# Eight-core two-layer transformer kernel: maxima copied between a pair's exponentials, alphas and last maxima of the first attention rearranged

### Which function is being tuned?

```python
x = x + _L0_attn_ref(_layernorm(x), Wqkv, Wproj, lambdas)       # "a0": causal, 32 score heads of 8, softmax
x = x + _L0_xattn_ref(_layernorm(x), ctx_768, ...)              # "c0": 16 heads, 512 keys, softmax; clip and NaN guard
x = x + _L0_ffn_ref(_layernorm(x), w1, b1, w2, b2)              # "f1": weights replaced by alpha * sign(w)
x = x + _L1_attn_ref(_layernorm(x), Wq, Wk, Wv, Wo)             # "a1": hyperbolic attention, 16 heads
x = x + _L1_xattn_ref(_layernorm(x), ctx_768, ...)              # "c1": 16 heads, 512 keys, softmax, then an MLP
x = x + _L1_ffn_ref(_layernorm(x), w_gate, w_up, w_down)        # "f2": silu(gate) * up

def _binarize(w):
    alpha = mean(abs(w), axis=1, keepdims=True)
    return alpha * sign(w)

attn = einsum('bhqd,bhkd->bhqk', q, k) * scale                  # c0 and c1
attn = softmax(clip(attn, -10000, 10000), axis=-1)
x = einsum('bhqk,bhkd->bqhd', attn, v)
```

### What does the change do?

In the cross attentions `c.lead` goes from 3 to 4, so that ScalarE's copy of a pair's maxima comes between the two exponentials of the pair ahead instead of behind both, and the flag's VectorE work comes behind the last fill. Part of the grams move into c0's fills, and GpSimd makes the binary weights behind all the splits of maxima. In the first attention the alphas (column sums of |w|) are computed in the tail; queries of the second 128 tokens are turned 128 tokens at a time; the maxima of the last unit no longer go through a DMA but are added by matmuls with a 0/1 table. One exponential-to-square-root table load is placed ahead of the tail of a1.

```diff
-GRAMS = (8, 47)
-NORM_WARM = dict(f1=5, a1=10, c1=8, f2=8)
+GRAMS = (0, 33, 4)
+NORM_WARM = dict(f1=5, a1=10, c1=8, f2=6)
...
-           + [("k", 1, 0), ("k", 1, 1)] + [("q", u, i) for u in (2, 3) for i in range(4)])
+           + [("k", 1, 0), ("k", 1, 1)] + [("q1", 1, i) for i in range(8)])
...
-    c.lead = 6 if kind == "causal" else 3
+    c.lead = 6 if kind == "causal" else 4
...
-            turns.append((first + c.key_tiles + (3.5 if g == c.groups - 2 else 0), g))
+            turns.append((first + c.key_tiles + (1.5 if g == c.groups - 2 else 0), g))
...
-    at += [(key, ("turns", g)) for g, key in enumerate((-2.0, -1.0, 1.9, 3.9)) if c.kind == "hyper"]
+    at += [(key, ("turns", g)) for g, key in enumerate((-2.0, -1.0, 1.9, 2.0003)) if c.kind == "hyper"]
...
-    at += [(c.unit_fills * (u + 1) - 0.5, ("split", u)) for u in range(c.units if not c.pool_splits else 0)]
+    at += [(c.unit_fills * (u + 1) - (0.5 if u < 3 else 0.99), ("split", u)) for u in range(c.units if not c.pool_splits else 0)]
...  TensorE, queries of the second tile and the 0/1 table in scores()
+                elif what == "q1":
+                    for c in range(4):
+                        last = nc.tensor.matmul(o[:, c * P:(c + 1) * P], nat[:, i, 4 * part + c, :], identb[:, :],
+                                                start=True, stop=True)
...
+                    picked = [pick[:, 2 * (h % c.unit_heads) + qt:2 * (h % c.unit_heads) + qt + 1].broadcast_to([P, P])
+                              for qt in range(TILES)] if t >= 3 * c.unit_steps else []
+                    for qt, x in enumerate(picked):
+                        nc.tensor.matmul(o[:, qt * P:(qt + 1) * P], x, m_last[:, :], start=False, stop=False, skip_group_check=True)
...
+                    if picked:
+                        nc.tensor.matmul(o[:, S:S + P], picked[1], m_last[:, :], start=False, stop=False, skip_group_check=True)
...  TensorE, attention_pe and tail_pe
-                        if k == "a0" and i in (6, 12, 18):
-                            pe.wait_ge(A["order_late"], 17 * r + {6: 7, 12: 13, 18: 17}[i])
+                        if k == "a0" and i in (6, 12):
+                            pe.wait_ge(A["order_late"], 17 * r + {6: 7, 12: 17}[i])
...
-                        if k in ("c0", "c1") and r == 0 and i < c.unit_fills + c.lead:
+                        if k == "c0" and r == 0:
+                            grams_pe(GRAMS[0] + GRAMS[1] + GRAMS[2] * i, GRAMS[2])
+                        if k == "c1" and i < c.unit_fills + c.lead:
...
-                        if k == "a0" and r == 0 and i in (9, 11, 13):
-                            alphas_pe((i - 9) // 2, f0 + c.fills)
...
+                if k == "a0" and r == 0:
+                    alphas_pe(0, c.fills)
                 pe.wait_ge(A["o_add"] if k == "a0" else A["o_nrm"], counts(k, r + 1)[2])
...
                 if k == "a0" and r == 0:
-                    pe.wait_ge(ld["weights"], 16 * 3)
-                    grams_pe(0, GRAMS[0])
+                    alphas_pe(1, c.fills)
...
                     last.then_inc(T["mm2"], 1)
+                    if r == 0:
+                        alphas_pe(2, c.fills)
...  ScalarE
-                if k == "c0" and r == 0:
-                    act.wait_ge(flag_of["gram"], 1)
-                    nc.scalar.activation(diag[:, :, :].rearrange("p a n -> p (a n)"), bank(6)[:, 0:S], ACT.Copy)\
-                        .then_inc(flag_of["gram"], 1)
...
                     if what == "maxima":
+                        if k == "c0" and r == 0 and i == 1:
+                            act.wait_ge(flag_of["gram"], 1)
+                            nc.scalar.activation(diag[:, :, :].rearrange("p a n -> p (a n)"), bank(6)[:, 0:S], ACT.Copy)\
+                                .then_inc(flag_of["gram"], 1)
...
-                        if k == "a0" and r == 0 and i == c.steps - 1:
-                            act.wait_ge(prep["alpha"], 1)
-                            nc.scalar.activation(alpha[:, 0:FH1], bank(4), ACT.Copy, scale=1.0 / D).then_inc(prep["alpha_ev"], 1)
...
+            def alphas_act():
+                act.wait_ge(prep["alpha"], 1)
+                nc.scalar.activation(alpha[:, 0:FH1], bank(4), ACT.Copy, scale=1.0 / D).then_inc(prep["alpha_ev"], 1)
+                nc.scalar.activation(alpha[:, FH1:FH1 + D], bank(5)[:, 0:D], ACT.Copy, scale=1.0 / FH1).then_inc(prep["alpha_ev"], 1)
...
             tail_act("a0")
+            alphas_act()
             norm_act("c0")
...
             attention_act("a1")
+            nc.scalar.activation(eps_col[:, 3:4], eps_col[:, 0:1], ACT.Sqrt)
             tail_act("a1")
...  VectorE
-                        if k == "c0" and i == 20:
+                        if k == "c0" and i == c.fills - 1:
                             flag_dve()
...
-                        nc.vector.tensor_copy(m_rows[0:NPART * n, i, :], bank(7)[0:NPART * n, S:S + P]).then_inc(A["m_ev"], 1)
+                        o = m_rows[0:NPART * n, i, :] if i < 3 else m_last[0:NPART * n, :]
+                        nc.vector.tensor_copy(o, bank(7)[0:NPART * n, S:S + P]).then_inc(A["m_ev"], 1)
...  GpSimd
-                    if k == "c0" and 1 <= u <= 4:
-                        binary_weights(u - 1)
...
             split_maxima("c0")
+            for i in range(2 * FH1 // PIECE):
+                binary_weights(i)
```

More of the change, by code:

```diff
@@ L234, in build_program @@
         m_rest = sb("m_rest", [P, 2, 16])
-        m_rows = sb("m_rows", [STACK, 4, P], BF16)
+        m_rows, m_last, pick = sb("m_rows", [STACK, 3, P], BF16), sb("m_last", [P, P], BF16), sb("pick", [P, 16], BF16)
         bn = sb("bn", [P, TILES, 6])
@@ L304, in build_program @@
         ld = sems("ld", "x a0 const second weights late check")
-        ini = sems("ini", "eps ones identb masks values keys rows zeros fresh")
+        ini = sems("ini", "eps ones identb masks pick values keys rows zeros fresh")
         NORM = "own mv sd xn tp xT"
@@ L318, in build_program @@
         ATT_MAX = " s_mm s_max m_split m_tp m_ev"
-        ROWS_IN = " row0 row1 row2 row3"
+        ROWS_IN = " row0 row1 row2"
         late_att = sems("late", ATT + ATT_MAX)
@@ L428, in batch_tile @@
             what, i, _ = BATCHES[b]
-            return i if what == "k" else i // 2
+            return i // 2 if what == "q" else i
         def highs_a0(r):
@@ L447, in batch_move @@
             dst = qs[0:64, :].rearrange("p (g c t) -> p c g t", c=32, t=4)
+            if what == "q1":
+                return dst[:, 4 * part:4 * part + 4, 32:64], src.rearrange("p (c g t) -> p c g t", c=4, t=4)
             return dst[:, 8 * part:8 * part + 8, 16 * i:16 * i + 16], src.rearrange("p (c g t) -> p c g t", c=8, t=4)
@@ L653, in attention_pe @@
                 f0, t0, g0, u0 = counts(k, r)
-                row = [A[f"row{u}"] for u in range(4)] if k == "a0" else []
+                row = [A[f"row{u}"] for u in range(3)] if k == "a0" else []
                 if k == "a0":
@@ L678, in attention_pe @@
                         score_fill(k, i, P if r == 0 else STACK).then_inc(A["s_mm"], 1)
-                        if k in ("c0", "c1") and r == 0 and i < c.unit_fills + c.lead:
+                        if k == "c0" and r == 0:
+                            grams_pe(GRAMS[0] + GRAMS[1] + GRAMS[2] * i, GRAMS[2])
+                        if k == "c1" and i < c.unit_fills + c.lead:
                             for _ in range(3):
-                                nc.tensor.matmul(bank(7)[:, 0:S], identb[:, :], mask_qk[:, 0:2, :].rearrange("p a b -> p (a b)"),
+                                nc.tensor.matmul(bank(6)[:, 0:S], identb[:, :], mask_qk[:, 0:2, :].rearrange("p a b -> p (a b)"),
                                                  start=True, stop=True)
@@ L713, in attention_pe @@
                             pe.wait_ge(A["m_ev"], m0 + i // 2 + 1)
-                        if k == "a0" and i % c.unit_steps == 0:
+                        if k == "a0" and i == 3 * c.unit_steps:
+                            pe.wait_ge(A["m_ev"], u0 + c.units)
+                            pe.wait_ge(ini["pick"], 2)
+                        elif k == "a0" and i % c.unit_steps == 0:
                             pe.wait_ge(row[i // c.unit_steps], 16 * (r + 1 + c.before["maxed"]))
@@ L943, in _ @@
             project_query("c0")
-            grams_pe(*GRAMS)
+            grams_pe(*GRAMS[:2])
             stacks_pe("c0")
@@ L1112, in attention_act @@
                             nc.scalar.activation(bin_t[:, 1, n:n + FH1], f1w[:, n:n + FH1], ACT.Abs).then_inc(prep["abs"], 1)
-                        if k == "a0" and r == 0 and i == c.steps - 1:
-                            act.wait_ge(prep["alpha"], 1)
-                            nc.scalar.activation(alpha[:, 0:FH1], bank(4), ACT.Copy, scale=1.0 / D).then_inc(prep["alpha_ev"], 1)
-                            nc.scalar.activation(alpha[:, FH1:FH1 + D], bank(5)[:, 0:D], ACT.Copy, scale=1.0 / FH1)\
```

(8 more changed lines are left out.)

### Where does the old version spend its time?

How to read it: one execution, slowest core, us unless ns; L and a number is a source line. 1 busy time by engine, 2 the same in 40 slices (tenths; PEclk the granted TensorE clock), 3 DMA queues, 4 the chain that set the end, 5 groups by cost and what they waited for, 6 DMA issues and landing times.

```text
span 219.3 us, 3997 instructions; the slowest of 8 cores (216.8 to 219.3 us)
## 1 busy us (share of the span) xinstructions
PE 178.6 (81%) x1501; PEld 103.5 (47%) x1501; DVE 119.1 (54%) x325; ACT 131.3 (60%) x206; POOL 80.8 (37%) x191
## 2 busy tenths in 40 slices
PE   7998998989679888598649977795559898987894
PEld 2475666758468433234235754333135444333653
DVE  0457897743553977854114557751666977731132
ACT  7576686557454677166355578883827476664441
POOL 7038887169930488311004001849300221210000
PEclk9999999999988999889966999999758999999579
DMA  6801000149937000000000000029100000000000
GB/s 143 253 23 12 8 1 7 48 95 224 230 82 205 0 3 0 0 3 0 7 7 3 0 0 1 0 75 134 10 0 3 1 0 1 3 0 3 0 0 24
DMA packets 7350, 8.84 MB, mean 40 GB/s; under 512 B 3452, under 2 KB 5116, under 8 KB 7324
## 3 DMA queue, kind: packets, MB, share of 16 engines
q1 hardware_dynamic: 6188, 5.76, 10.9%
q0 software_dynamic: 992, 2.36, 5.2%
q10 hardware_dynamic: 144, 0.39, 0.7%
HBM read 7.48 MB, written 0.98 MB: 39 GB/s over the span
## 4 chain that ended last, share of the span: by engine, by line
PE 61%; ACT 17%; DVE 16%; issue 5%; DVEq 0%
ACT probs L1107 10%; PE ps L647 9%; PE ps L610 7%; PE ps L583 4%; PE ps L931 4%; PE ps L469 3%; PE ps L753 3%; ACT qc L1098 2%; PE ps L793 2%; PE ps L876 2%; PE ps L682 2%; PE ps L799 2%; PE ps L598 2%; PE ps L621 2%; PE ps L527 1%
## 5 line engine op out<-in xcount | busy, mean ns | idle before, releaser
L1107 ACT ACTIVATE probs<-ps 128x1024 f32<-128x1024 f32 (+1 forms) x48 | 45.2, 952 | 28.8 <-PE ps L610 19.8
L1353 DVE TENSOR_REDUCE mx<-ps 128x1 f32<-128x512 f32 x64 | 40.5, 684 | 16.6 <-PE ps L583 16.6
L583 PE MATMUL ps<-ks_c,qc 128*128 128x512 bf16 x64 | 22.9, 394 | 3.7 <-DVE mx L1353 2.8
L610 PE MATMUL ps<-qc,ks_c 128*128 128x256 bf16 x128 | 19.8, 278 | 5.4 <-ACT qc L1098 5.4
L392 POOL CAST nat<-mx 128x4 bf16<-128x4 f32 x16 | 3.2, 201 | 51.9 <-DVE mx L1353 51.7
L647 PE MATMUL ps<-probs,v_c 128*32 128x256 f32 x256 | 19.7, 398 | 1.1 <-ACT probs L1107 1.1
L1369 DVE RECIPROCAL rden<-ps 128x8 f32<-128x8 f32 x20 | 4.1, 207 | 27.1 <-PE ps L753 27.0
L610 PEld LDWEIGHTS ps<-qc,ks_c 128*128 128x128 bf16 x128 | 11.2, 99 | 15.5 <-ACT qc L1098 8.6
L469 PE MATMUL ps<-mask_qk,identb 128*128 128x512 bf16 x55 | 17.8, 485 | 0.0
L1360 DVE TENSOR_REDUCE mx<-ps 128x2 f32<-128x512 f32 x16 | 11.0, 687 | 3.2 <-PE ps L600 2.4
L583 PEld LDWEIGHTS ps<-ks_c,qc 128*128 128x128 bf16 x64 | 5.6, 97 | 14.7 <-DVE mx L1353 12.1
(11 more groups left out here) (282 smaller groups left out, 393.9 us busy)
## 6 DMA issues: line engine op xcount, KB each, us to landing
chk<-ctx_all SPq DMA_DIRECT2D x1, 1344.0 KB, 17.1
ks_c<-parts_k_c POOLq DMA_DIRECT2D x8, 128.0 KB, 4.6
chk<-x_all SPq DMA_DIRECT2D x1, 1024.0 KB, 11.1
parts_k_c<-parts_ck POOLq DMA_DIRECT2D x2, 384.0 KB, 3.5
f2w<-w_f SPq DMA_DIRECT2D x1, 576.0 KB, 5.6
f1w<-w_f SPq DMA_DIRECT2D x1, 512.0 KB, 7.5
ks_c<-parts_k_c POOLq DMA_DIRECT2D x8, 64.0 KB, 6.0
wa<-w_a ACTq DMA_DIRECT2D x1, 384.0 KB, 5.8
```

The lines of the kernel that those rows point to most:

```text
L583: return nc.tensor.matmul(o, pair_of(h)[base:base + n, qt * P:(qt + 1) * P], k_stack[k][base:base + n, h * SC:(h + 1) * SC], start=True, s ...
L610: last = nc.tensor.matmul(flat[:, kt * S:(kt + 1) * S], kk[:, t * SC + kt * P:t * SC + (kt + 1) * P], pair_of(t), start=True, stop=True)
L1107: nc.scalar.activation(o[:, :, 0:n], slot[:, :, 0:n], ACT.Exp, scale=SCALE, bias=eps_col[:, 2:3] if c.kind == "hyper" else 0.0).then_inc(A ...
L1353: return nc.vector.tensor_reduce(mx[:, f:f + 1], src, AX.X, ALU.max, negate=True)
```

### How fast was the old version?

| | before |
|---|---|
| time, median of 3 | 221.37 us (221.06 to 221.81) |
| the profiled execution | 221.13 us, span of its slowest core 219.3 us |
| spans of the 8 cores | 216.8 to 219.3 us |
| busy share of the span: TensorE, ScalarE, VectorE, GpSimd | 81%, 60%, 54%, 37% |
| the chain that ended last, by engine | PE 61%, ACT 17%, DVE 16%, issue 5% |

### What happened to the run time?

Change in run time: -1.3%.

| | before | after |
|---|---|---|
| time, median | 221.42 us (20 runs, 220.28 to 222.85) | 218.45 us (20 runs, 217.95 to 221.26) |
| ratio to before | | 0.9865, 95% interval 0.9852 to 0.9879 |
| spans of the 8 cores in the profiled execution | 216.8 to 219.3 us | 214.5 to 216.3 us |
| busy share TensorE, ScalarE, VectorE, GpSimd | 81%, 60%, 54%, 37% | 82%, 61%, 55%, 37% |
| the chain that ended last: PE, ACT, DVE, POOL | 61%, 17%, 16%, 0% | 56%, 9%, 24%, 4% |

The kernel became faster by 1.35%, 3.0 us, where 8 us had been forecast. To see where, the spans are cut at the same instructions of TensorE in both profiles (first transpose of each attention's output, query projection, first fill); each entry is the median over the 8 cores.

The account below looks back on a forecast made before the run. No engine alone was the bound; in the cross attentions a loop through all three was. Savings of 4.4, 2.0, 1.3, 1.2, 0.5 and 0.7 less 1.5 gave 8.6 us, about 213; forecast 213.5 us, range 210.3 to 218.0.

Parts of the forecast that it names:

- The flag: In c0, its VectorE work held TensorE 2.75 us; behind the last fill perhaps 0.8 us at the thirteenth step: 2.0 us saved.
- The pairs: Cross attentions: the copy wait goes, TensorE's about 3.4 us replaces 3.85 us a pair; 2.2 us saved each, 4.4 us together.
- The table load in the tail of a1: Tail of a1: a 1.28 us table load is on the chain; loaded ahead it saves 1.2 us.
- The shorter row of grams: Start of c0: query turns waited behind 47 grams; 14 fewer save 1.3 us.
- The late table load between a0 and c0: Behind ScalarE's copies of the alphas, the load delays the square root and the copy of xT: 1.5 us lost.
- the forecast's own parts, 1.9 and 1.3 us: First attention: alphas leave TensorE's busy stream (1.9 us), 24 matmuls with the table put back 1.3 us; 0.7 us saved.
- Two warming matmuls fewer before f2: Before f2: two warming matmuls fewer save 0.5 us.

### Why was the forecast wrong?

Some words first: c0 and c1 are the two cross attentions, a0 and a1 the attentions ahead of each. A fill is a block of scores whose row maxima VectorE takes, a turn is TensorE's transposing of the maxima of a pair, and the grams are small matmuls that serve the flag checked in c0.

**What made the kernel faster.** Two things, of which the forecast had one. It was right that TensorE's next scores would no longer wait for ScalarE's copy of a pair's maxima, which had stood behind both exponentials of the pair ahead. With the lead of the cross attentions alone put back, the ratio to before went from 0.9865 to 0.996: this reordering carries 2.1 of the 3.0 us, and c1 went back from 34.7 to 36.0 us. The other is that GpSimd makes the binary weights behind all the splits of maxima; the forecast had no term for it. With the flag's VectorE work behind fill 20 again, putting the weights back between the splits cost another 4.1 us (ratio 0.9746 to 0.9929), nearly all of it in c0, which went from 38.6 to 42.5 us, as long as before the change (42.6 us). The move of the flag took 2.6 us of that gain back. Both moves together are worth 1.4 us; with the 2.1 us of the reordering that is 3.5 us, where 3.0 us was measured and each of these differences is known to some 0.7 us. The smaller terms below come to nearly nothing together.

**Why it was 3.0 us and not 8.** The range of 210.3 to 218.0 us missed 218.45 us. The terms were summed to 8.6 us, and about half of the shortfall lies in c0: -4.2 us forecast, -1.5 us measured.

- *The flag (the step that failed).* The forecast said that its VectorE work, moved from fill 20 to behind the last fill, would cost 0.8 us instead of 2.75 us. It cost as much as before. The work stands in VectorE's queue ahead of the normalising of a group, for which TensorE's last turn of maxima waits: 2.81 us idle, then, on the slowest core, a granted clock of 0.66 over 5 us. The forecast looked only at the matmul that takes the flag's sums, a step later, and not at what else queues behind the work on VectorE. Put back behind fill 20 alone, the flag made the kernel 2.6 us faster than the changed one (ratio 0.9746), since GpSimd is silent there now: with its binary weights there again, two of the flag's small operations took 0.58 and 0.77 us instead of 0.22 us each, and TensorE's stop was 1.93 us instead of 0.69 us. With the flag's VectorE work left out the kernel was 3.9 us faster than the changed one (0.9691). Once the weights are out of the way, the move has the sign opposite to the forecast.
- *The pairs.* Forecast were 2.2 us saved in each cross attention over its eight pairs, with TensorE's own 3.4 us as the next bound; c1 saved 1.3 us. From 3.85 to 3.4 us would have been 3.6 us over eight pairs, of which the forecast took 2.2 us, and not all pairs had the 3.85 us that it started from: from turn to turn the first two distances in c1 were 2.7 and 2.9 us, the later ones 3.4 to 4.0 us. The next bound was a loop that the order itself closes: last fill, maximum, GpSimd's four operations, turn, scores and products, next pair's last fill, 3.58 us a pair. With the split cut to one operation the last four pairs took 3.27 us in the mean, TensorE busy for 13.0 of 13.1 us, and the kernel was 4.0 us faster than the changed one; the same cut in the kernel before left c1 at 36.3 us. The estimate of 3.4 us was near the bound below the loop, but the wait of the turn for the split, and the scores placed behind the turn, were not read.
- *The table load in the tail of a1.* Forecast 1.2 us, measured 0.25 us over the stretch. The term was mis-sized: of the load's 1.28 us before, 0.7 us ran beside VectorE's two operations for which the square root waits anyway. The square root started 0.56 us earlier in relation to the squaring that feeds it (1.70 us behind its start before the change, 1.14 us after). The rest is the stretch's own spread: it took 9.6 to 10.3 us in the six profiles with the early load, 10.1 and 10.3 us in the two without.
- *The shorter row of grams.* Forecast 1.3 us, measured 0.8 us from the projection to the first fill. The late table load left TensorE idle 2.22 us just ahead, and on the slowest core 65 to 70 us ran at a granted clock of 0.52 (0.76 before), so that 33 grams took 3.4 us where 47 had taken 4.2 us. The term depends on the clock: on the core that had 1.00 all through the stretch before, the 47 grams took 2.7 us and the stretch 4.83 us, on the two that had it after, the 33 grams 1.9 us and the stretch 4.74 us, so that nothing was left to gain there.
- *a1.* Not forecast: +0.45 us between the tails of c0 and a1 (40.1 to 40.7 us in the six profiles with the new order of turns, 39.6 and 40.0 us in the two without). From the first turns to the last products a1 took 13.79 us instead of 13.09 us on the slowest cores. The fourth group of turns now stands ahead of the scores that had stood ahead of it, and waits 0.26 us for VectorE's copies of the third; ScalarE then stands idle 0.90 us before the next exponentials, where it had no such wait. This is read from the two traces alone; no run tested it.

**The smaller terms.** The late table load between a0 and c0 cost 1.33 us on the median core (forecast 1.5 us), and a0 itself saved 0.7 us as forecast (the forecast's own parts, 1.9 and 1.3 us, give 0.6 us), though by which of its parts was not tested. Two warming matmuls fewer before f2 were forecast at 0.5 us and gave that only in part: from the sum x_res to the copy xT of f2 the slowest core took 2.86 us instead of 3.09 us, while the seven others had taken 2.86 us before as well. The stretch from the tail of c1 to the end varies by more.

### What carries over to other kernels?

When a wait is taken out of a loop across engines, follow the new order once round through every engine's in-order queue before naming the next bound; here it was four operations of 0.2 us on the least busy engine. Work that is moved "to where the engine has time" holds up whatever stands behind it in that queue, so ask which semaphore comes next there and who waits for it. And a long ScalarE function table load moves with the instruction in front of it: copies put ahead of a square root push its load onto the path. A price read on the slowest core may hold the clock of that core: read the granted clock on the others before it goes into a sum.

### What did the runs show of the hardware?

Small VectorE operations with two SBUF inputs were stretched by GpSimd. The two that add squares of a 128x1 column took 0.22 us each while GpSimd was silent, and 0.57 to 0.77 us in every profile shown here in which its 128x256 operations of 0.72 us ran beside them; in the profile after they end at 97.53 and 98.33 us, GpSimd's operations at 97.51 and 98.31 us, each time 0.02 us earlier. In the run with the binary weights between the splits, an operation of VectorE with one input took 0.15 us beside a GpSimd operation (86.77 to 87.49 us), and the next one, with two inputs, 0.49 us (87.02 to 87.51 us). The Trainium skill, "SBUF — State Buffer", section "SBUF: two separate sides", says that the port pair shared by the two engines is an exclusive lock, also for a VectorE operation with two SBUF inputs against a GpSimd operation that reads SBUF, and that the one that starts later is fully blocked. The traces agree in that VectorE was freed only when GpSimd had ended. On who comes first they go both ways: in the same run an operation with two inputs that began 0.03 us ahead of GpSimd's (87.55 and 87.58 us) took its 0.16 us, while the one of 0.77 us had also begun 0.03 us ahead by the records and was held all the same.

TensorE's clock could go down after short stops, but not always. The granted clock in the mean of the 5 us behind the stop in c0 was:

| stop of TensorE | kernel | clock behind it |
|---|---|---|
| 2.81 us | changed | 0.50 to 0.68 on seven cores, 1.00 on one |
| 2.75 us | before | 0.66 on five cores, 1.00 on three |
| 2.23 us | before, with the split cut to one operation | 1.00 on all eight |
| 1.93 us | flag behind fill 20, weights between the splits | 0.66 to 0.68 on all eight |
| 1.73 us | changed, with the lead back to 3 | 0.58 to 0.74 on six cores, 1.00 on two |
| 0.69 us | flag behind fill 20 | 1.00 on all eight |

So the length of the stop does not decide alone, and what else does is not shown here. What the fall costs is: in the kernel before, c0 took 42.6 to 43.0 us on the cores where the clock fell and 40.3 to 41.2 us on those where it did not. Leaving out the flag's work took away 2.36 us of idle time and shortened c0 by 3.6 us in the median.
